# Five early mask exponentials, part buffers that share their memory, and a new order between the third and the fourth layer of a graph network

## The chip, the cores and the metric

The kernel runs on one core of a Trainium2 chip. The metric is device time in microseconds (us) for one execution over all eight graphs. Several executions were timed, and one more was recorded by the hardware profiler; a reading of the profile stands against the time of that one execution. The engines are TensorE (PE; PEld is its weight load), VectorE (DVE), ScalarE (ACT), GpSimd (POOL) and SyncE (SP), which issues the transfers. TensorE's clock has two levels here, 1.2 and 2.4 GHz; the profile shows the granted share, 1.00 being 2.4 GHz.

## The reference

Eight graphs of 1024 nodes with 256 features and a 0/1 adjacency (self loops set) pass through four layers in a row, in float32:

- First layer: one-head graph attention with a leaky slope. Its logits are a query number of the row plus a key number of the column; masked logits go through softmax, times the projected features, plus the input.
- Second layer: one-head dot-product attention under the mask, an output projection, residual and layer norm.
- Third layer (an index of 0 in the code's `layer`, names ending in 2): eight heads of 32, logits plus log(clip(adjacency, 1e-8)), softmax, output projection, residual and layer norm.
- Fourth layer (`layer` 1, names ending in 3): layer norm first, eight heads, logits plus (2 adj - 1), softmax, weights times (0.25 + 0.75 adj), renormalised, output projection and residual; then a feed-forward block of 1024 with gelu.

The core of the fourth layer's weighting, cut:

```
logits = logits + (2.0 * adj - 1.0)
weights = jax.nn.softmax(logits, axis=-1)
weights = weights * (0.25 + 0.75 * adj)
weights = weights / jnp.maximum(weights.sum(axis=-1, keepdims=True), 1e-06)
```

In the kernel the exponential of a logit is multiplied by a mask value and the row's sum is divided out later, so the third layer's mask is max(adj, 1e-8) and the fourth's is (adj + 1/3) exp(2 adj - 1), the same up to a factor.

## The kernel before, in words

A loop runs over the graphs, one after the other; a graph takes about an eighth of the span. Each engine has its own hand-written list of instructions, and they meet by counting semaphores. Nodes are cut into T = 8 tiles of 128; a mask tile `mask[:, t, :]` is 128 x 1024.

**Parts.** For the third and the fourth layer, TensorE makes q and k for four heads at a time (`features_by`, L608). ScalarE writes their high bf16 part and VectorE the low part into `parts` (L201), in eight part units (`PART_UNITS`, L125; ScalarE L1073 to L1082, VectorE L1426 to L1440). `parts[0]`, heads 0 to 3, and `parts[1]`, heads 4 to 7, together fill `region_p`, whose four quarters are also the ring of probabilities `probs` (L199, RING = 4). SyncE then moves 24 pieces of each into `q_aug` and `k_aug`, three by three (L505 to L514), after which comes the row of maxima of head 1 (`max_row(1)`, L516). Its `max_row(0)` stands in between (L514).

**Heads.** `head` on each engine goes through the tiles t of head h. TensorE (L695) makes scores for a row maximum of a tile AHEAD = 12 tiles further on (L720), the scores of the tile (L709), and the product with the values of the tile LAG = 3 back (L752). VectorE takes the maxima (L1287), ScalarE the exponentials: of a VectorE tile in place in PSUM (L977), of a GpSimd tile into the ring (L981). The mask product is VectorE's from PSUM (L1273) or GpSimd's in the ring (L1552); `POOL_TILES` (L41 to L43) says which tiles are GpSimd's. At tile 2 of head 0 ScalarE waits until the transfers of heads 4 to 7 have landed, since ring slots 2 and 3 are `parts[1]` (L969 to L972). TensorE waits for the same transfers ahead of head 2 (L787). At t = 5 TensorE turns the next head's maxima into a row (`rows_of_maxima`, L745), ScalarE copies it out (L999), SyncE moves it into `q_aug`. At t = 3 ScalarE copies out the sums of the head before (L1006), and SyncE moves them (L526 to L534).

**Banks.** Scores use a ring of three PSUM banks (`SCORE_BANKS`); when the maxima are over, VectorE tiles from the 54th on use another of four (`LATE_BANKS`, L90). The inverse row sums of four heads are taken by VectorE (L1224), spread over the partitions by TensorE (`spread`, L638; at `SPREAD_AT` = head 6, tile 6 for the first four heads, after head 7 for the others) and multiplied in (`normalize_heads`, L1226). After that come the output products (L617): o for heads 0 to 6 in two halves, z for head 7, one for each tile.

**The fourth layer's mask.** ScalarE's `adjacency_exp` (L956) makes exp(2 adj - 1) of a mask tile, 128 x 1024, into one of two slots of `mask_exp`; VectorE's `make_mask3` (L1253) combines it with the mask tile in place, when the third layer's head 7 is done with that tile. Two exponentials go into head 5 and two into head 7 (`EARLY_EXPS`, L101), three masks into head 7 (`EARLY_MASKS`, L102). Exponentials 4 and 5 and masks 3 to 5 follow head 7, exponentials 6 and 7 stand between the norm rounds, masks 6 and 7 in the fourth layer's first part units. `mask_exp` is also the memory of `k_diff`, GpSimd's difference of key halves (L1545).

**The passage.** At the third layer's end the nodes are normed in four quarters, and each twice: k = 0 for the layer norm of the third layer, k = 1 for the one that opens the fourth. `NORM_ORDER` (L156) is the common order of rounds on VectorE (sums and variances), GpSimd (L1562, L1568) and ScalarE (L1108). Between its rounds ScalarE empties the next graph's first steps: transposes of x (`next_turn`), the key row (`next_key`), the projected values (`next_values`). On TensorE these are `next_keys` (L798), which waits for all emptyings ahead of the key product on both ScalarE and VectorE (L804), and `next_values` (L812), four tiles there and two in either half of the fourth layer's part features (L867). `LINEAR` (L110) lists these units in order and so sets the PSUM bank of each (`bank_of`).

## Time and profile before

| what | value |
|---|---|
| median of 3 runs | 4634.57 us (4631.34 to 4640.51) |
| the profiled execution, its own time | 4639.11 us |
| its span, first to last instruction | 4637.3 us |
| mean granted clock of TensorE | 0.949 |
| busy: PE, DVE, ACT, POOL | 4155.8, 2909.7, 2173.9, 1880.1 us |

Busy is the sum of an engine's instructions and says nothing of what waits for what. That is read from the list of waits (the idle time of an engine before a line, and what ended it), from windows of the span, and from the timeline, in which instructions of a kind that follow each other are one row. Times in a timeline are from the start of the span; the third graph lies between about 1204 and 1774 us.

### The profile page before, as it was taken

The numbers are of one execution on the slowest core, as the hardware profiler recorded it, in microseconds if no ns is written. First come the engines' busy times: TensorE is split into PE (matmuls) and PEld (weight loads), VectorE is DVE, ScalarE is ACT, GpSimd is POOL, SyncE is SP. The second block draws the span as 40 slices with busy tenths as digits, with TensorE's granted clock in tenths as the row PEclk, the third lists the DMA queues.
The fourth block names the chain that finished last, engine by engine and source line by source line (L and its number), as shares of the span: only waits on it lengthen the run. The fifth ranks groups of instructions, "written<-read, shape, count | busy, mean of one in ns | idle before, by whom it ended". The sixth has DMA issues, their size and how long they took to land.

```text
span 4637.3 us, 70037 instructions
## 1 busy us (share of the span) xinstructions
PE 4155.8 (90%) x21296; PEld 2246.0 (48%) x21296; DVE 2909.7 (63%) x5220; ACT 2173.9 (47%) x3846; POOL 1880.1 (41%) x1035
## 2 busy tenths in 40 slices
PE   7897998979989799898998889988899888998899
PEld 5534465334754347443474334744347443474435
DVE  3686636866468664686546865467655676457773
ACT  3364533655336553365533555245552455434553
POOL 1173601746026460264503645036540365404562
PEclk9999998999989999899998999989999899999999
DMA  3201102011020110201111011110111101111010
GB/s 108 69 9 29 45 20 64 9 31 43 24 60 9 31 43 29 57 8 31 43 30 55 8 32 42 33 53 7 32 44 35 49 7 33 43 39 45 6 34 12
DMA packets 97521, 162.47 MB, mean 35 GB/s; under 512 B 24672, under 2 KB 48736, under 8 KB 97120
## 3 DMA queue, kind: packets, MB, share of 16 engines
q1 hardware_dynamic: 97120, 157.59, 11.7%
q8 instruction: 195, 3.19, 0.3%
q14 instruction: 206, 1.69, 0.1%
HBM read 83.25 MB, written 8.39 MB: 20 GB/s over the span
## 4 chain that ended last, share of the span: by engine, by line
PE 41%; POOL 27%; issue 21%; DVE 6%; SPq 2%; ACT 2%; DMA 1%; POOLq 0%; DVEq 0%; ACTq 0%
POOL region_p L1552 23%; PE ps L604 9%; PE ps L612 8%; PE ps L674 7%; PE ps L846 4%; PE ps L759 4%; PE ps L738 3%; SPq L511 2%; PE ps L663 2%; PE ps L710 2%; POOL rstd L1562 1%; POOL y L1617 1%; DMA region_k<-region_p 1%; DVE region_p L1324 1%; PE ps L583 1%
## 5 line engine op out<-in xcount | busy, mean ns | idle before, releaser
L1552 POOL TENSOR_TENSOR region_p<-region_p,mask 128x1024 f32<-128x1024 f32 x608 | 1443.0, 2390 | 571.1 <-ACT region_p L981 571.1
L759 PE MATMUL ps<-region_p,shelf 128*64 128x512 f32 x4096 | 1110.1, 622 | 20.8 <-POOL region_p L1552 14.5
L1287 DVE TENSOR_REDUCE row_max_bf<-ps 128x1 bf16<-128x1024 f32 x832 | 1015.7, 1223 | 179.4 <-PE ps L738 165.1
L981 ACT ACTIVATE region_p<-ps 128x512 f32<-128x512 f32 x1216 | 661.7, 595 | 556.1 <-PE ps L710 417.9
L710 PE MATMUL ps<-region_q,region_k 97*64 97x512 bf16 x4096 | 689.4, 394 | 160.0 <-ACT region_p L981 120.5
L1273 DVE TENSOR_TENSOR region_p<-ps,mask 128x512 f32<-128x512 f32 x832 | 532.3, 681 | 244.4 <-ACT ps L977 244.3
L738 PE MATMUL ps<-region_k,region_q 96*64 96x512 bf16 x3712 | 590.2, 389 | 14.6 <-DVE row_max_bf L1283 14.6
L1562 POOL TENSOR_TENSOR rstd<-var_eps,minus_half 128x2 f32<-128x2 f32 (+1 forms) x160 | 119.8, 749 | 1076.7 <-DVE var_eps L1206 1076.7
L977 ACT ACTIVATE ps<-ps 128x512 f32<-128x512 f32 x832 | 447.9, 581 | 186.4 <-PE ps L710 178.7
L710 PEld LDWEIGHTS ps<-region_q,region_k 97*64 97x64 bf16 x4096 | 243.7, 111 | 557.2 <-DVE region_p L1273 155.8
L738 PEld LDWEIGHTS ps<-region_k,region_q 96*64 96x64 bf16 x3712 | 205.1, 111 | 464.6 <-issue 425.0
L759 PEld LDWEIGHTS ps<-region_p,shelf 128*64 128x64 f32 x4096 | 294.8, 140 | 214.6 <-issue 73.7
L612 PE MATMUL ps<-y_t,wf 128*128 128x512 f32 x512 | 237.4, 624 | 36.7 <-DVE y_t L1181 32.2
L1581 POOL TENSOR_SCALAR region_p<-mask 128x1024 f32<-128x1024 f32 x64 | 72.3, 1130 | 474.6 <-PE ps L663 455.9
L612 PE MATMUL ps<-y_t,w_q 128*128 128x512 f32 x384 | 188.1, 631 | 58.0 <-DVE y_t L1181 17.5
L1064 ACT ACTIVATE region_p<-region_p,neg_top 128x1024 f32<-128x1024 f32 x64 | 73.5, 1148 | 350.8 <-DVE neg_top L1401 350.8
L846 PE MATMUL ps<-y_t,region_q 128*128 128x512 f32 x512 | 229.7, 594 | 6.4 <-DVE shelf L1379 6.4
L674 PE MATMUL ps<-values,region_k 128*128 128x256 f32 x1024 | 232.4, 382 | 0.0
L674 PE MATMUL ps<-shelf,region_k 128*128 128x256 f32 x1024 | 231.6, 379 | 0.0
L1283 DVE CUSTOM_DVE_ANT_0 lead<-lead,ps 128x512 bf16<-128x512 bf16 x192 | 124.5, 685 | 134.2 <-ACT lead L992 133.1
L674 PEld LDWEIGHTS ps<-values,region_k 128*128 128x128 f32 x1024 | 191.8, 192 | 24.2
L674 PEld LDWEIGHTS ps<-shelf,region_k 128*128 128x128 f32 x1024 | 189.6, 190 | 23.1
(164 smaller groups left out, 5146.2 us busy)
## 6 DMA issues: line engine op xcount, KB each, us to landing
mask<-in_adj SPq DMA_DIRECT2D x64, 512.0 KB, 7.3
mask<-in_adj_t SPq DMA_DIRECT2D x64, 512.0 KB, 3.5
region_q<-region_p SPq DMA_DIRECT2D x384, 64.0 KB, 2.0
region_k<-region_p SPq DMA_DIRECT2D x384, 64.0 KB, 2.0
y_t<-o_raw SPq DMA_DIRECT2D x224, 64.0 KB
x_in<-in_x SPq DMA_DIRECT2D x9, 1024.0 KB, 5.9
result<-y SPq DMA_DIRECT2D x32, 256.0 KB, 2.1
sums<-o_raw SPq DMA_DIRECT2D x224, 2.0 KB
```

Source lines behind the costliest of these rows:

```text
L604: last = nc.tensor.matmul(ps[:, bank, j * D:(j + 1) * D], lhs(c, t), rhs[:, c, :], start=(c == 0), stop=(c == tiles - 1))
L612: last = nc.tensor.matmul(ps[:, bank, :], weight[:, c, m * P:(m + 1) * P], y_t[:, c, half * HALF:(half + 1) * HALF], start=(c == 0), stop= ...
L674: last = nc.tensor.matmul(ps[:, 6 + (t - 1) % 2, 0:D], probs_t[:, (t - 1) % 2, k, :], (values0, values)[layer][:, k, :], start=(k == 0), s ...
L710: last = nc.tensor.matmul(ps[64 * m:64 * m + 64, BANKS["scores", h, t, c], :], k_aug[0:AUG, h, t * P + 64 * m:t * P + 64 * m + 64], q_aug[ ...
L738: last = nc.tensor.matmul(ps[64 * m:64 * m + 64, pair_of(n, t) + c, :], q_aug[0:AUG - 1, n, t * P + 64 * m:t * P + 64 * m + 64], keys, sta ...
L759: last = nc.tensor.matmul(ps[64 * c:64 * c + 64, VALUE_BANK, :], values_and_one, probs[:, t % RING, c * HALF:(c + 1) * HALF], start=(t == ...
L846: last = nc.tensor.matmul(ps[:, 2 * (t % 2) + n, :], q_t[:, c, t * P:(t + 1) * P], y_t[:, c, n * HALF:(n + 1) * HALF], start=(c == 0), sto ...
L977: nc.scalar.activation(scores_t, scores_t, ACT.Exp, scale=DK ** -0.5).then_inc(exp_done, 1)
L981: nc.scalar.activation(probs[:, t % RING, c * HALF:(c + 1) * HALF], scores_t, ACT.Exp, scale=DK ** -0.5).then_inc(exp_done, 1)
L1273: nc.vector.tensor_tensor(probs[:, t % RING, cut], ps[:, BANKS["scores", h, t, c], :], mask[:, t, cut], ALU.mult).then_inc(masked_dve, 1)
L1287: nc.vector.tensor_reduce(row_max_bf[i][:, t:t + 1], flat[:, pair_of(h[1], t) * HALF:(pair_of(h[1], t) + 2) * HALF], AX.X, ALU.max)\
L1552: nc.gpsimd.tensor_tensor(p, p, mask[:, t, :], ALU.mult).then_inc(masked_pool, 1)
```

## The change

`parts[1]` moves from the ring into the two slots of `mask_exp`, and ScalarE's wait at tile 2 of head 0 goes. `k_diff` gets memory of its own. The exponentials get eight places (`exp_slots`): 0 and 1 in `mask_exp`, 2 in the key row, 3 and 4 in the projected values of the first layer, 5 to 7 in `mask_exp` again. Exponentials 0 to 4 go one each into heads 2 to 6 of the third layer, 5 and 6 behind head 7, 7 into the fourth layer's part units; masks 0 and 1 are made in head 7, 2 to 4 behind it, 5 to 7 in the part units. ScalarE waits for all masks ahead of the first unit of `parts[1]`, and for three, four and five masks ahead of the key row and the values. GpSimd has four tiles in head 6 and three in head 7, which were four and four; the first spread and its normalisation come a tile sooner; late banks begin a tile sooner. The norm rounds are all k = 0, then all k = 1. The eight value products follow the key product in a row, and the key product waits for ScalarE's emptying of x's last transpose alone. The output products begin with banks 2 and 3.

```diff
-POOL_TILES[H - 2] = (0, 2, 4, 5)
-POOL_TILES[H - 1] = (1, 3, 4, 6)
+POOL_TILES[H - 2] = (0, 2, 4, 6)
+POOL_TILES[H - 1] = (0, 3, 6)
...
-SPREAD_AT = (H - 2, 6)
+SPREAD_AT = (H - 2, 5)
...
-        late = (item[0] == "scores" and item[1] * T + item[2] >= H * T - AHEAD + 2
+        late = (item[0] == "scores" and item[1] * T + item[2] >= H * T - AHEAD + 1
...
-EARLY_EXPS = {H - 3: {1: 0, 4: 1}, H - 1: {4: 2, 6: 3}}
-EARLY_MASKS = {2: 0, 4: 1, 5: 2}
+EARLY_EXPS = {2: {3: 0}, 3: {3: 1}, 4: {3: 2}, 5: {3: 3}, 6: {2: 4}}
+EARLY_MASKS = {2: 0, 4: 1}
...
-    ("x_t", range(4), "A"), ("key0", range(2), "A"), ("proj0", range(4), "A"),
-    ("y3_t", range(2), "AD"), ("proj0", range(4, 6), "A"), ("q3.0", range(1), "D"), ("k3.0", range(1), "D"),
-    ("y3_t", range(2, 4), "AD"), ("proj0", range(6, 8), "A"), ("q3.0", range(1, 2), "D"), ("k3.0", range(1, 2), "D"),
+    ("x_t", range(4), "A"), ("key0", range(2), "A"), ("proj0", range(8), "A"),
+    ("y3_t", range(2), "AD"), ("q3.0", range(1), "D"), ("k3.0", range(1), "D"),
+    ("y3_t", range(2, 4), "AD"), ("q3.0", range(1, 2), "D"), ("k3.0", range(1, 2), "D"),
...
-        return i
+        return (i + 2) % 4
...
-NORM_ORDER = [(0, 0, 0), (0, 1, 0), (0, 2, 0), (0, 0, 1), (0, 1, 1), (0, 3, 0), (0, 2, 1), (0, 3, 1),
+NORM_ORDER = [(0, 0, 0), (0, 1, 0), (0, 2, 0), (0, 3, 0), (0, 0, 1), (0, 1, 1), (0, 2, 1), (0, 3, 1),
               *((1, i, 1) for i in range(4))]
-SCALED_AFTER = {(1, 0): 0, (2, 0): 1, (0, 1): 2, (2, 1): 3}
+SCALED_AFTER = {(1, 0): 0, (2, 0): 1, (3, 0): 2, (0, 1): 3}
...
-        parts = [region_p[:, 2 * N * g:2 * N * (g + 1)].bitcast(BF16).rearrange("p (s n) -> p s n", s=4) for g in range(C)]
         mask_exp = sb("mask_exp", [P, 2, N])
+        parts = [region_p[:, 0:2 * N].bitcast(BF16).rearrange("p (s n) -> p s n", s=4),
+                 mask_exp[:, :, :].rearrange("p r n -> p (r n)").bitcast(BF16).rearrange("p (s n) -> p s n", s=4)]
...
+        k_diff = sb("k_diff", [P, 2, HALF], BF16)
+        exp_slots = [mask_exp[:, 0, :], mask_exp[:, 1, :], key_row[:, :],
+                     values0[:, 0:4, :].rearrange("p t d -> p (t d)"), values0[:, 4:8, :].rearrange("p t d -> p (t d)"),
+                     mask_exp[:, 0, :], mask_exp[:, 1, :], mask_exp[:, 0, :]]
...
-                wait_all_emptied(pe, b, "x_t", 4)
+                wait_emptied(pe, b, "x_t", 3)
...
-                        if layer:
-                            next_values(b, range(4 + 2 * half, 6 + 2 * half))
...
-                        next_values(b, range(4))
+                        next_values(b, range(T))
...
-                if t >= 2:
-                    act.wait_ge(g3_ready, b * T + t - 1)
-                nc.scalar.activation(mask_exp[:, t % 2, :], mask[:, t, :], ACT.Exp, bias=minus_ones[:, 0:1],
+                if t >= 5:
+                    act.wait_ge(g3_ready, b * T + (1, 2, 6)[t - 5])
+                nc.scalar.activation(exp_slots[t], mask[:, t, :], ACT.Exp, bias=minus_ones[:, 0:1],
...
-                    if (h, t) == (0, 2):
-
-                        for later_head in range(4, H):
-                            act.wait_ge(aug_loaded[later_head], b * AUG_COUNT + 16 * AUG_DMAS * (layer + 1))
...
-                        if layer and u in (0, 2):
-                            next_values(b, range(4 + u, 6 + u))
+                        if layer and u == 0:
+                            empty_turn(b, "y3_t", 0)
+                        if layer and u == 2:
+                            adjacency_exp(b, 7)
+                        if layer and u == 4:
+                            act.wait_ge(g3_ready, b * T + T)
...
-                            elif place == 2:
-                                adjacency_exp(b, 6)
-                                for c in range(2):
-                                    next_key(b, c)
-                            elif place in (3, 4):
+                            elif place in (2, 3):
+                                act.wait_ge(g3_ready, b * T + 3)
+                                next_key(b, place - 2)
+                            if 3 <= place < 7:
+                                act.wait_ge(g3_ready, b * T + (4 if place < 5 else 5))
                                 next_values(b, range(2 * place - 6, 2 * place - 4))
...
-                        elif t < 2:
-                            make_mask3(b, T - 2 + t)
+                        elif t < 3:
+                            make_mask3(b, 5 + t)
...
-                        if t == 6:
+                        if t == 5:
                             normalize_heads(b, layer, 0)
...
-                    if layer:
-                        pool.wait_ge(g3_ready, b * T + T)
...
-                    if layer == 0:
-                        pool.wait_ge(g_ready, b * T + T)
+                    pool.wait_ge((g_ready, g3_ready)[layer], b * T + T)
```

## Rows read from the trace of the kernel before

**Rows 1.** The waits of the whole run: engine line <- releaser: us, times, longest us.
```profile
ACT region_p L981 <- DMA region_k<-region_p: 137.7, 16, 9.1
```

**Rows 2.** Windows (us; busy us (count) PE, PEld, DVE, ACT, POOL; clock; DMA; GB/s).
```profile
1391.00:1463.00 72.00, 72.00 (x483) 28.00 (x481) 64.59 (x70) 48.19 (x91) 58.20 (x25) 1.00 0.04 11
...
1573.20:1580.40 7.20, 0.00 (x0) 0.00 (x0) 1.74 (x2) 0.00 (x0) 0.00 (x0) 0.59 0.41 99
```

**Rows 3.** Timeline of the third layer's head 0: start us, us, engine line [idle before <-releaser].
```profile
1374.13 0.64 PE L710 MATMUL ps<-region_q,region_k 97*64 97x512 bf16 x2 [7.20 <-ACT region_p L981]
...
1379.82 0.27 PE L749 MATMUL ps<-ident_bf,row_max_bf 128*8 128x128 bf16 x1
```

**Rows 4.** Timeline of the fourth layer's heads 0 and 1.
```profile
1576.99 1.86 SPq L511 DMA_DIRECT2D region_k<-region_p  x3
...
1581.13 0.64 PE L710 MATMUL ps<-region_q,region_k 97*64 97x512 bf16 x2 [7.95 <-ACT region_p L981]
...
1585.85 0.22 PE L749 MATMUL ps<-ident_bf,row_max_bf 128*8 128x128 bf16 x1
...
1591.81 0.60 PE L710 MATMUL ps<-region_q,region_k 97*64 97x512 bf16 x4
```

**Rows 5.** Timeline of the third layer's head 5 on ScalarE.
```profile
1449.40 0.59 ACT L1006 COPY o_raw<-ps 128x512 f32<-128x512 f32 x1
...
1452.93 1.15 ACT L960 ACTIVATE mask_exp<-mask,minus_ones 128x1024 f32<-128x1024 f32 x1
...
1463.93 0.59 ACT L1006 COPY o_raw<-ps 128x512 f32<-128x512 f32 x1
```

**Rows 6.** The page's DMA issues: op xcount, KB each, us to landing.
```profile
mask<-in_adj SPq DMA_DIRECT2D x64, 512.0 KB, 7.3
...
region_k<-region_p SPq DMA_DIRECT2D x384, 64.0 KB, 2.0
```

**Rows 7.** The page's costliest groups: GpSimd's mask products.
```profile
L1552 POOL TENSOR_TENSOR region_p<-region_p,mask 128x1024 f32<-128x1024 f32 x608 | 1443.0, 2390 | 571.1 <-ACT region_p L981 571.1
```

**Rows 8.** Timeline of the third layer's heads 6 and 7 and what follows.
```profile
1467.43 0.22 PE L749 MATMUL ps<-ident_bf,row_max_bf 128*8 128x128 bf16 x1
...
1473.09 0.41 PE L710 MATMUL ps<-region_q,region_k 97*64 97x512 bf16 x2 [1.52 <-DVE y_t L1232]
...
1478.95 0.59 ACT L1006 COPY o_raw<-ps 128x512 f32<-128x512 f32 x1
...
1490.61 5.39 PE L759 MATMUL ps<-region_p,shelf 128*64 128x512 f32 x12
...
1495.92 0.75 PE L625 MATMUL ps<-w_o,y_t 128*128 128x256 f32 x2
```

**Rows 9.** Timeline of the fourth layer's heads 6 and 7 and what follows.
```profile
1673.41 0.22 PE L749 MATMUL ps<-ident_bf,row_max_bf 128*8 128x128 bf16 x1
...
1686.62 0.59 ACT L1006 COPY o_raw<-ps 128x512 f32<-128x512 f32 x1
...
1692.36 0.95 DVE L1224 RECIPROCAL sums<-sums 128x128 f32<-128x128 f32 x1 [0.39 <-DMA y_t<-o_raw]
...
1695.12 2.79 PE L759 MATMUL ps<-region_p,shelf 128*64 128x512 f32 x12
...
1697.84 0.70 PE L625 MATMUL ps<-w_o,y_t 128*128 128x256 f32 x2
```

**Rows 10.** Timeline of the part features (first row: third layer) and of the passage.
```profile
1329.63 3.78 PE L612 MATMUL ps<-y_t,w_q 128*128 128x512 f32 x4 [2.10 <-DVE y_t L1178]
...
1517.42 6.63 PE L808 MATMUL ps<-region_q,key_w 128*128 128x512 f32 x8 [8.30 <-DVE y L1249]
...
1518.83 0.69 POOL L1562 TENSOR_TENSOR rstd<-var_eps,minus_half 128x2 f32<-128x2 f32 x1 [1.55 <-DVE var_eps L1206]
...
1527.71 1.09 PE L583 MATMUL ps<-ident,shelf 128*128 128x128 f32 x8 [0.17 <-ACT shelf L1108]
...
1541.11 1.98 PE L612 MATMUL ps<-y_t,w_q 128*128 128x512 f32 x4 [2.50 <-DVE y_t L1181]
```

More of the change, by code:

```diff
@@ L895, in _ @@
             wait_all_emptied(pe, 0, "key0", 2)
-            next_values(0, range(4))
-            wait_lin(pe, 0, "proj0", 3)
-            pe.sem_inc(lin_done, PLACE[("proj0", 4)] - PLACE[("proj0", 3)] - 1)
-            next_values(0, range(4, 6))
-            wait_lin(pe, 0, "proj0", 5)
-            pe.sem_inc(lin_done, PLACE[("proj0", 6)] - PLACE[("proj0", 5)] - 1)
-            next_values(0, range(6, 8))
+            next_values(0, range(T))
             wait_lin(pe, 0, "proj0", T - 1)
@@ L1100, in whole @@
                     if layer == 0:
-                        for t in (4, 5):
+                        for t in (5, 6):
                             adjacency_exp(b, t)
@@ L1116, in whole @@
                                     next_turn(b, c)
-                            elif place == 2:
-                                adjacency_exp(b, 6)
-                                for c in range(2):
-                                    next_key(b, c)
-                            elif place in (3, 4):
+                            elif place in (2, 3):
[3 more added lines that the diff above has]
+                                act.wait_ge(g3_ready, b * T + (4 if place < 5 else 5))
                                 next_values(b, range(2 * place - 6, 2 * place - 4))
-                            elif place == 5:
-                                adjacency_exp(b, 7)
-                            if (i, k) == (2, 1):
-                                empty_turn(b, ("y3_t", "h_t")[layer], 0)
+                            if layer and i == 2:
+                                empty_turn(b, "h_t", 0)
                 for i in range(2 * F):
@@ L1140, in _ @@
                 next_key(0, i)
-            for i, n in ((0, 4), (4, 2), (6, 2)):
-                next_values(0, range(i, i + n))
-                wait_emptied(act, 0, "proj0", i + n - 1)
-                after = emptied_before("proj0", i + n)[0] if i + n < T else N_ACT
-                act.sem_inc(act_emptied, after - emptied_before("proj0", i + n - 1)[0] - 1)
+            next_values(0, range(T))
+            wait_emptied(act, 0, "proj0", T - 1)
+            act.sem_inc(act_emptied, N_ACT - emptied_before("proj0", T - 1)[0] - 1)
             layer0_start(1)
@@ L1258, in make_mask3 @@
                 wait_masked(dve, b, 0, H - 1, t)
-                nc.vector.scalar_tensor_tensor(mask[:, t, :], mask[:, t, :], 1.0 / 3.0, mask_exp[:, t % 2, :],
+                nc.vector.scalar_tensor_tensor(mask[:, t, :], mask[:, t, :], 1.0 / 3.0, exp_slots[t],
                                                ALU.add, ALU.mult).then_inc(g3_ready, 1)
@@ L1423, in whole @@
                     n = "23"[layer]
+                    if layer:
+                        empty_turn("y3_t", 0)
                     for u, (g, q_or_k, half) in enumerate(PART_UNITS):
@@ L1468, in whole @@
                     if layer == 0:
-                        for t in (3, 4, 5):
+                        for t in (2, 3, 4):
                             make_mask3(b, t)
@@ L1477, in whole @@
                         part = y[:, 2 * i:2 * i + 2, :]
-                        if (at, i, k) == (0, 3, 1):
-                            empty_turn("y3_t", 0)
                         if (layer, k) != (0, 1):
```

1 line of the change is left out of this document (removed).

## The prediction, made before the changed kernel ran

> **What bounds the kernel now.** I read the waits first, then the windows, then the timeline of the third of the eight graphs, which repeats in the others. In the list of waits one line has a cause that repeats exactly: ScalarE's exponentials wait for a part transfer 16 times, 137.7 us in all [rows 1]. Sixteen is two layers times eight graphs. The windows tell two kinds of stage apart [rows 2]: over five inner heads TensorE is busy for 72.00 of 72.00 us at the full clock (2.4 GHz), so nothing outside it matters there; in a window of 7.20 us inside the fourth layer's head 0 it does nothing at all. The kernel is thus bound by TensorE in heads 1 to 5, and by waits in four places of each graph: the start of either attention layer, the end of either, and the passage from the third layer to the fourth. The change touches these and hardly anything else.
>
> **A, B: head 0 no longer waits for all transfers.** Before, the second parts lie in ring slots 2 and 3 of the probabilities, so ScalarE waits at tile 2 of head 0 until the transfers of heads 4 to 7 have landed. In the third layer TensorE then stands still for 7.20 us, and after it runs at the low clock: from there to the transpose of the maxima it takes 5.69 us [rows 3]. In the fourth layer it is 7.95 us, and 4.72 us to the same transpose [rows 4]. With these parts in the mask exponentials' memory the wait goes. TensorE's own wait for the same transfers stands before head 2, some 25 us further on, long after they have landed.
> How much comes back? At least the stall itself: 7.2 and 7.9. At most also what the low clock costs behind it. A tile takes 14.53 us / 8 = 1.82 us at the full clock [rows 5], and what lies between the stall and the transpose is about 1.6 tiles, so 2.9 us: upper ends 7.2 + 2.8 = 10.0 and 7.95 + 1.8 = 9.8. I take A = 8.5 (the third layer is at the low clock ahead of the stall, so part of it will stay) and B = 9.3 (the fourth is at the full clock).
> What is late next? The row of maxima of head 1 is queued on SyncE behind the last part transfers. In the fourth layer the last three issues start at 1576.99 and take 1.86; with an issue of the row's own (some 0.7) and a landing of 2.0 as for the parts [rows 4, 6], it is there at 1581.6. Head 1's first scores stand at 1591.81 now; 9.3 us sooner is 1582.5. That just fits, so no loss is put down, but it caps B at 10.2.
>
> **C, D: the end of the last head.** VectorE's maxima are over, so TensorE has less to do for each tile and waits for the others. The change gives GpSimd seven tiles of heads 6 and 7 instead of eight, at 2.39 each [rows 7], and spreads the first four heads' inverse sums one tile sooner. I count from the transpose of head 7's maxima to the first output product: now 1495.92 - 1467.43 = 28.5 in the third layer [rows 8] and 1697.84 - 1673.41 = 24.4 in the fourth [rows 9].
> After: the sums of head 6 are copied out 11.5 us behind the transpose now [rows 8]; the wait of 1.52 for the first spread's normalisation shrinks by an estimated 1.2, so 10.3. The copy is 0.6, its transfers land 5.15 later (1692.36 less the copy's end at 1687.21), the reciprocal is 0.95; from its end to the last three tiles are 1.81, in which TensorE also finishes an earlier tile, so 1.1 for the spread alone; the three tiles take 2.7 at the full clock [rows 9]. Sum 20.9. GpSimd's last tile, tile 6, is done ahead of that by my count. Gains: 28.5 - 20.9 = 7.6 and 24.4 - 20.9 = 3.5.
> From the 7.6 comes off the exponential now in head 6, 1.15: there ScalarE feeds an engine without slack. C = 6.4, D = 3.5. Lower ends: in C only the low clock at the end goes, 5.39 - 2.79 = 2.6 for the same 12 instructions [rows 8, 9]; in D only the 1.5 of the spread.
>
> **F: four more exponentials in heads 2 to 5.** I cost them at nothing: head 5 now holds one of 1.15 between two copies that are 14.53 apart [rows 5], and the five-head window shows TensorE never idle. The cover is ScalarE's own idle time; if it were gone, 4 x 1.15 = 4.6 would be lost.
>
> **E: from the third layer to the fourth.** Now the key product waits 8.30 us for VectorE's last sums, then runs at the low clock; ScalarE waits for it, and the normed quarters 0 and 1, whose factors are ready, stand behind that wait in its order. The six norm rounds that the two first quarters of the normed rows need are the same six in the old order and the new; the sixth has its factors at 1518.83 + 1.0 = 1519.8 [rows 10]. In the new order the sixth is the second normed quarter: ScalarE needs 1.1 for it, so its transposes start at about 1521 and not at 1527.71, 6.6 us sooner. The key wait falls on ScalarE's copies alone, done by then. The other half gains a further 1.4, since the value emptyings leave ScalarE's list between the halves: 8.0 at the full clock.
> Against it: the value products that filled TensorE there are gone as well. Rows show both outcomes after such a gap: after 2.10 us four products took 3.78 (low clock), after 2.50 us 1.98 (full) [rows 10]. A half has eight, so a half at the low clock costs about 3.5. I take one half of two: E = 4.5, between 1.0 (both) and 8.0 (none). New waits come with it, all in ScalarE's order: the key row for three masks, the values for four and five, the last exponential for six, the second parts for all eight. Behind the first ones stand the norm quarters, behind the last the second parts, and behind those the transfers of heads 4 to 7, which nobody needs before head 2. VectorE makes masks 2 to 4 right behind the heads' normalisation, from exponentials that are done since head 6, so the first waits find them done; masks 5 to 7 (one more than now) fall between the part units, where VectorE waits for features anyway. I cost these at 0, within E's bounds. GpSimd's wait for all masks moves from ahead of its key differences, which get memory of their own, to ahead of its first tile; it was met at either place, cost 0. The other bank and the wider set of late tiles for head 6 only carry C and D; the change of the output banks makes the first x transpose wait for VectorE's sum of the third output group, under 1 us beside the norm rounds, cost 0. The Trainium skill (TensorE: Matmul & The Clock Gate, "What's actually happening") says that the throttled state is the default and activity releases it; by that rule both halves run low, E is 1.0 and the time some 28 us longer. The row at 1541.11 disagrees, the one at 1329.63 agrees.
>
> **Sum.** 8.5 + 9.3 + 6.4 + 3.5 + 4.5 = 32.2 us a graph, 258 for eight. The profiled execution took 4639.1 (span 4637.3), 4.5 above the median of 4634.6; so 4381 on its scale, 4377 on the median's.
>
> **Rivals.** (1) Head 1 waits instead of head 0: its maxima row, behind SyncE's 48 transfers, lands late. Were it as slow as the slowest loads of this queue, 7.3 [rows 6], it would be there at 1586.8, so B is 5.0, and A by the same lag some 6: 6.8 a graph less, 4431. For it: queue order; against: transfers of this size land in 2.0. Chance 0.12.
> (2) The passage does not shorten: VectorE's order, the part units' wait for all eight masks, or the clock eat it. E = 0: 4377 + 36 = 4413. Chance 0.14.
> (3) Slower: with the idle stretches gone, TensorE's clock falls within the heads. They are some 200 us of a graph; to lose 32.2 the clock would have to be 200 / 232 = 0.86 of full there; at 0.80 the heads grow by 50 us, 18 a graph net, 4777. Against: over 72 us without a gap the clock is 1.00 [rows 2], and the low levels seen stand behind idle stretches. Chance 0.03. That the wait does not really go is no rival of weight: TensorE's remaining wait for these transfers stands before head 2.
>
> **Numbers.** Forecast 0.70, rivals 0.12, 0.14, 0.03, and 0.01 for no change. With all lower ends at once a graph gains 7.2 + 7.9 + 2.6 + 1.5 + 1.0 - 4.6 = 15.6 (4510), with all upper 10.0 + 9.8 + 7.6 + 3.5 + 8.0 = 38.9 (4323). All low at once is unlikely, and rivals 1 and 2 end inside: 4320 to 4470. A measurement of this kernel can tell about 0.2% from no change; faster by more 0.96, within 0.01, slower 0.03.
>
> **What would show it.** In the profile after: no wait of ScalarE for a part transfer; some 30 us a graph less, of it about 18 ahead of head 1's end in both layers together; heads 2 to 5 still 14.5 to 14.7 apart; the stretch from head 7's transpose to the first output product near 21 in both layers; the key product right behind ScalarE's copies; the part features at either clock. Wrong if heads 1 or 2 begin with a new wait of over 2 us, if heads 2 to 5 grow by 1 us each, or if the ends of the layers stay above 24.

## The result and the profile after

| | before | after |
|---|---|---|
| median, us | 4632.95 (4 runs) | 4343.24 (4 runs, 4342.47 to 4345.42) |
| ratio, 95% interval | 1 | 0.9373 [0.9357, 0.9389] |
| profiled execution / its span, us | 4639.1 / 4637.3 | 4342.5 / 4340.7 |
| mean granted clock of TensorE | 0.949 | 0.986 |

The gain is 290 us; the forecast was 258 (4377, range 4320 to 4470). Where it came from is read by cutting each graph at rows of TensorE's timeline that stand in both traces. This table is worked out from those rows: us between two of them, mean of the first seven graphs (the last one has no next graph behind it); outside the rest, the graphs of one kernel differ by 0.5 us at most here. "T0" to "T7" are the transposes of the maxima of heads 0 to 7, "out" is the first output product. A lead product is one that makes scores for a row maximum ahead of head 0 (L738 before, L742 after). "Half 0" and "half 1" are the two halves of the nodes in the fourth layer's part features; each starts with four products with `w_q`.

| stage of a graph | before | after | gain | forecast |
|---|---|---|---|---|
| third layer: first lead product to T0 | 14.26 | 12.62 | 1.64 | none |
| third layer: T0 to T1 (term A) | 20.86 | 10.99 | 9.87 | 8.5 |
| third layer: T1 to T6 (F) | 73.03 | 72.98 | 0.05 | 0 |
| third layer: T6 to T7, T7 to out (C) | 14.58 + 28.53 | 16.32 + 20.30 | 6.49 | 6.4 |
| out to features of half 0, half 0 to half 1 (E) | 36.39 + 8.79 | 29.66 + 8.98 | 6.54 | 4.5 |
| features of half 1 to the fourth layer's first lead product, from there to T0 | 12.08 + 12.62 | 12.15 + 12.62 | -0.07 | 0 |
| fourth layer: T0 to T1 (B) | 20.03 | 10.99 | 9.04 | 9.3 |
| fourth layer: T1 to T6 (F) | 72.98 | 72.98 | 0 | 0 |
| fourth layer: T6 to T7, T7 to out (D) | 14.58 + 24.50 | 15.93 + 19.73 | 3.42 | 3.5 |
| the rest | 219.91 | 219.53 | 0.38 | 0 |
| a graph | 573.14 | 535.78 | 37.36 | 32.2 |

Eight times 37.36 is 299; the two spans differ by 296.6.

**Heads 0 and 1.** The list of waits of the changed kernel has no wait of ScalarE for a part transfer, against 137.7 us in [rows 1]. Its exponentials wait for scores alone, at most 1.5 us at a time (columns: engine, line, releaser; us in all, times, longest).

```profile
ACT region_p L973 <- PE ps L714: 380.8, 561, 1.5
```

The timeline of TensorE in the third layer's head 0, the same stretch as [rows 3], shows what is left where 7.20 us were idle: waits of 0.83 and 0.67 us, and the transposes 10.99 us apart.

```profile
1278.07 0.22 PE L753 MATMUL ps<-ident_bf,row_max_bf 128*8 128x128 bf16 x1
...
1284.40 0.41 PE L714 MATMUL ps<-region_q,region_k 97*64 97x512 bf16 x2 [0.83 <-DVE region_p L1265]
...
1287.86 0.41 PE L714 MATMUL ps<-region_q,region_k 97*64 97x512 bf16 x2 [0.67 <-DVE region_p L1265]
...
1289.06 0.22 PE L753 MATMUL ps<-ident_bf,row_max_bf 128*8 128x128 bf16 x1
```

In the fourth layer, the same stretch as [rows 4], the row of maxima of head 1 is issued by SyncE behind the last part transfers, as foreseen; head 1's first scores stand 5.95 us behind the transpose (5.96 before: 1591.81 less 1585.85) and wait for nothing; from the end of the row's issue to them it is 1.78 us. So the row was in time, if not by much.

```profile
1473.14 0.22 PE L753 MATMUL ps<-ident_bf,row_max_bf 128*8 128x128 bf16 x1
...
1476.62 0.69 SPq L506 DMA_DIRECT2D region_q<-max_rows  x1
...
1479.09 0.60 PE L714 MATMUL ps<-region_q,region_k 97*64 97x512 bf16 x4
```

**The clock.** Windows of the changed kernel (us, busy us and count of PE, PEld, DVE, ACT, POOL; granted clock; DMA; GB/s): heads 1 to 5 of the third layer, its head 0, the stretch from T6 to the output product, the features of the fourth layer's half 0, and a part of those features.

```profile
1289.06:1362.04 72.98, 72.98 (x487) 28.33 (x485) 65.60 (x71) 50.90 (x94) 58.45 (x25) 1.00 0.06 14
...
1278.07:1289.06 10.99, 8.21 (x60) 2.78 (x58) 10.28 (x17) 7.43 (x15) 9.16 (x4) 1.00 0.37 90
1362.04:1398.66 36.62, 34.37 (x228) 13.69 (x226) 29.21 (x38) 23.20 (x44) 23.60 (x10) 1.00 0.04 10
...
1428.41:1437.39 8.98, 6.26 (x16) 2.97 (x17) 4.49 (x5) 3.08 (x4) 0.00 (x0) 0.81 0.00 0
1429.20:1432.40 3.20, 3.20 (x5) 1.23 (x4) 0.02 (x1) 0.69 (x1) 0.00 (x0) 0.50 0.00 0
```

The inner heads are as full as before and at the full clock (2.4 GHz). Head 0 and the layer's end, which had low stretches in [rows 3, 8], are now at 1.00 too. Of the stages that the forecast has a term for, only the passage keeps the low level (1.2 GHz, 0.50 in the last row): in one half of two, and there in a part of the products.

**The end of the third layer.** Timelines of ScalarE (head 6) and of TensorE (to the output product), against [rows 5, 8].

```profile
1372.92 1.15 ACT L956 ACTIVATE values<-mask,minus_ones 128x1024 f32<-128x1024 f32 x1
1373.96 0.59 ACT L998 COPY o_raw<-ps 128x512 f32<-128x512 f32 x1
1387.38 0.59 ACT L998 COPY o_raw<-ps 128x512 f32<-128x512 f32 x1
```

```profile
1377.27 1.16 PE L650 MATMUL ps<-sums,sel 16*128 16x128 f32 x16 [0.19 <-DVE sums L1216]
1378.36 0.22 PE L753 MATMUL ps<-ident_bf,row_max_bf 128*8 128x128 bf16 x1
...
1381.51 0.41 PE L714 MATMUL ps<-region_q,region_k 97*64 97x512 bf16 x2 [0.23 <-DVE y_t L1224]
...
1394.85 1.16 PE L650 MATMUL ps<-sums,sel 16*128 16x128 f32 x16 [0.50 <-DVE sums L1216]
1395.94 2.80 PE L763 MATMUL ps<-region_p,shelf 128*64 128x512 f32 x12
1398.66 0.70 PE L629 MATMUL ps<-w_o,y_t 128*128 128x256 f32 x2
```

The sums of head 6 are copied 9.02 us behind the transpose (1387.38 less 1378.36; before 11.52), the wait of 1.52 for the first spread's normalisation is 0.23, and the last three tiles take 2.80 instead of 5.39. But the first spread (16 products) now stands ahead of the transpose.

**The passage.** Timeline of TensorE, against [rows 10].

```profile
1413.27 3.69 PE L812 MATMUL ps<-region_q,key_w 128*128 128x512 f32 x8 [1.23 <-ACT region_q L927]
1416.80 7.11 PE L821 MATMUL ps<-w_fc,region_q 128*128 128x257 f32 x32
1423.92 1.09 PE L587 MATMUL ps<-ident,shelf 128*128 128x128 f32 x8
1428.41 3.12 PE L616 MATMUL ps<-y_t,w_q 128*128 128x512 f32 x4 [3.40 <-ACT y_t L931]
1431.33 2.48 PE L616 MATMUL ps<-y_t,w_k 128*128 128x512 f32 x4
...
1437.39 1.98 PE L616 MATMUL ps<-y_t,w_q 128*128 128x512 f32 x4 [2.71 <-DVE y_t L1173]
```

The key product follows ScalarE's copies (a wait of 1.23 for 8.30) at the full clock (3.69 for 6.63), all 32 value products stand behind it, and half 0 begins 6.73 us sooner behind the output product. Half 0 runs partly at the low level (3.12 and 2.48 where 1.98 and 1.88 are the full clock's), half 1 does not.

### The profile page after: what moved, and what is told of

Read it like the earlier page. It is cut to its first block and busy times, and to the rows that moved or that the text cites. A ratio compares the mean times of both kernels' runs of the same rounds, so it can differ in the third digit from the quotient of the medians.

```text
span 4340.7 us, 70018 instructions
## 1 busy us (share of the span) xinstructions
PE 4041.1 (93%) x21296; PEld 2193.5 (51%) x21296; DVE 2902.9 (67%) x5252; ACT 2176.2 (50%) x3846; POOL 1828.8 (42%) x1019
## 3 DMA queue, kind: packets, MB, share of 16 engines
q1 hardware_dynamic: 97120, 157.59, 12.4%
## 5 line engine op out<-in xcount | busy, mean ns | idle before, releaser
L1544 POOL TENSOR_TENSOR region_p<-region_p,mask 128x1024 f32<-128x1024 f32 x592 | 1388.8, 2360 | 418.5 <-ACT region_p L973 416.6
L763 PE MATMUL ps<-region_p,shelf 128*64 128x512 f32 x4096 | 1052.6, 595 | 11.9 <-ACT o_raw L998 11.9
L973 ACT ACTIVATE region_p<-ps 128x512 f32<-128x512 f32 x1184 | 647.2, 595 | 381.0 <-PE ps L714 380.8
L714 PE MATMUL ps<-region_q,region_k 97*64 97x512 bf16 x4096 | 662.4, 383 | 33.1 <-DVE region_p L1265 26.5
L1265 DVE TENSOR_TENSOR region_p<-ps,mask 128x512 f32<-128x512 f32 x864 | 552.9, 682 | 99.1 <-ACT ps L969 98.9
L742 PE MATMUL ps<-region_k,region_q 96*64 96x512 bf16 x3712 | 575.3, 380 | 14.6 <-DVE row_max_bf L1275 14.6
L969 ACT ACTIVATE ps<-ps 128x512 f32<-128x512 f32 x864 | 464.7, 580 | 146.2 <-PE ps L714 137.5
L714 PEld LDWEIGHTS ps<-region_q,region_k 97*64 97x64 bf16 x4096 | 227.7, 108 | 432.4 <-DVE region_p L1265 175.9
L742 PEld LDWEIGHTS ps<-region_k,region_q 96*64 96x64 bf16 x3712 | 200.6, 109 | 449.3 <-issue 401.1
L763 PEld LDWEIGHTS ps<-region_p,shelf 128*64 128x64 f32 x4096 | 277.6, 136 | 190.9 <-issue 57.0
L616 PE MATMUL ps<-y_t,w_q 128*128 128x512 f32 x384 | 196.9, 656 | 71.7 <-ACT y_t L931 26.5
```

Of the source, the lines that this page charges most:

```text
L616: last = nc.tensor.matmul(ps[:, bank, :], weight[:, c, m * P:(m + 1) * P], y_t[:, c, half * HALF:(half + 1) * HALF], start=(c == 0), stop= ...
L714: last = nc.tensor.matmul(ps[64 * m:64 * m + 64, BANKS["scores", h, t, c], :], k_aug[0:AUG, h, t * P + 64 * m:t * P + 64 * m + 64], q_aug[ ...
L742: last = nc.tensor.matmul(ps[64 * m:64 * m + 64, pair_of(n, t) + c, :], q_aug[0:AUG - 1, n, t * P + 64 * m:t * P + 64 * m + 64], keys, sta ...
L763: last = nc.tensor.matmul(ps[64 * c:64 * c + 64, VALUE_BANK, :], values_and_one, probs[:, t % RING, c * HALF:(c + 1) * HALF], start=(t == ...
L969: nc.scalar.activation(scores_t, scores_t, ACT.Exp, scale=DK ** -0.5).then_inc(exp_done, 1)
L973: nc.scalar.activation(probs[:, t % RING, c * HALF:(c + 1) * HALF], scores_t, ACT.Exp, scale=DK ** -0.5).then_inc(exp_done, 1)
```

## The experiments

Each is the changed kernel with one edit, but for the first, which is the kernel before. Ratios are to the kernel before. In the stages, T, out and "half" are as in the table above, us a graph.

**own_parts: the removed wait alone, in the kernel before.** The second parts leave the ring: their q half lies in slot 1 of `mask_exp`, with a wait of ScalarE for all masks ahead of it, their k half in new memory. ScalarE's wait for the transfers goes; tiles, orders and early exponentials stay as before.

```diff
+q_parts = mask_exp[:, 1, :]...
+k_parts = own_parts[:, :]...
...
-                    if (h, t) == (0, 2):
-                        for later_head in range(4, H):
-                            act.wait_ge(aug_loaded[later_head], ...)
```

> The kernel before with one part of the change alone: the second parts leave the ring (their q half lies in slot 1 of the mask exponentials, their k half in 4 KB of new memory) and ScalarE's wait at tile 2 of head 0 goes; the order, the tiles and the exponentials stay as before. Theory: the two starts of the attention layers give back what they gave in the whole change, 20.85 - 10.99 = 9.9 us and 20.05 - 11.0 = 9.1 us a graph from one maxima transpose to the next, 152 us for eight graphs, perhaps 1.6 a graph more where the third layer's lead stage runs at the full clock: 4480, or 4468. Rival (the stall only moves to the row of maxima or to head 2, and the gain of the whole change came with the other parts): under 5 us a graph, above 4590.

Measured: 4469.21 us (4465.95 to 4473.8), 0.9643 [0.9629, 0.9658]: 166 us, 20.8 a graph. T0 to T1 is 10.99 and 10.98 in the two layers, which is what the changed kernel has, and the lead stage is 12.62, not 14.26. The other stages of the heads are as before, but for the fourth layer's end, which no edit touches: T7 to out is 23.55 for 24.50 (28.59 for 28.53 in the third layer). So A and B are worth 18.9 us a graph by themselves and need nothing else of the change.

**wait_back: the wait put back.** Only the wait, with the second parts where the change has them.

```diff
+                    if (h, t) == (0, 2):
+                        for later_head in range(4, H):
+                            act.wait_ge(aug_loaded[later_head], ...)
```

> The changed kernel with ScalarE's wait for the transfers of heads 4 to 7 put back at tile 2 of head 0, nothing else. Theory: both stalls return, 19 us a graph, so 4343 + 152 = 4495, and the stretch between the first two maxima transposes is 20 to 21 us again in both layers. Rival (with memory of their own the transfers would be early enough that the wait costs little, under 3 us each): below 4391.

Measured: 4501.97 us (4499.42 to 4505.43), 0.9711 [0.9696, 0.9726], 158.7 more than the changed kernel. The row of [rows 1] is back in the list of waits, and the stall in TensorE's timeline:

```profile
ACT region_p L976 <- DMA region_k<-mask_exp: 137.1, 16, 9.0
```

```profile
1336.63 0.64 PE L714 MATMUL ps<-region_q,region_k 97*64 97x512 bf16 x2 [7.78 <-ACT region_p L976]
```

T0 to T1 is 20.31 and 20.02. From both sides the wait is worth 159 to 166 us, over half of the gain; A and B are 151 of own_parts' 166, and the rest stands in the lead stage and at the fourth layer's end.

**tail_back: the old tiles, spread, late tiles and banks at the end of a layer.**

```diff
-POOL_TILES[H - 2] = (0, 2, 4, 6)
-POOL_TILES[H - 1] = (0, 3, 6)
+POOL_TILES[H - 2] = (0, 2, 4, 5)
+POOL_TILES[H - 1] = (1, 3, 4, 6)
...
-SPREAD_AT = (H - 2, 5)
+SPREAD_AT = (H - 2, 6)
...
-        late = (... >= H * T - AHEAD + 1
+        late = (... >= H * T - AHEAD + 2
...
-        return (i + 2) % 4
+        return i
...
-                        if t == 5:
+                        if t == 6:
                             normalize_heads(b, layer, 0)
```

> The changed kernel with the end of the heads as before: GpSimd's tiles of heads 6 and 7, the place of the first spread and its normalisation, the first late tile, the order of the output banks. The early exponentials and masks stay as changed. Theory: the two ends lose what they gained, 6.45 + 3.34 = 9.8 us a graph, less what the third mask in head 7 cost there (by the rows before, a mask of 3.39 beside GpSimd and the low clock behind it, some 3 in the third layer): 6.8 to 9.8, so 4398 to 4421. Rival (the ends gained by the exponentials and masks leaving head 7, and the tiles and the spread are worth nothing): within 10 us of 4343.

Measured: 4404.39 us (4396.91 to 4414.2), 0.9504 [0.9487, 0.9521], 61 more. T6 to out is 40.31 in the third layer and 37.70 in the fourth, against 36.62 and 35.66: 3.7 of C's 6.5 and 2.0 of D's 3.4 go back, the other 2.8 and 1.4 stay, though head 7 has its old tiles. In the third layer the two exponentials and a mask have left head 7, and the last twelve products take 2.79, not 5.39; that their leaving did this was not tried by itself. In the fourth layer the 1.4 is the clock. The wait of 1.52 for the first spread's normalisation is back, as before, but the second group of value products behind it is at the low level in the kernel before (first row) and at the full clock here (second row), here in six graphs of the first seven:

```profile
1682.00 1.92 PE L759 MATMUL ps<-region_p,shelf 128*64 128x512 f32 x4
```

```profile
1590.88 1.02 PE L763 MATMUL ps<-region_p,shelf 128*64 128x512 f32 x4
```

A further 1.6 was lost in the second half's features (13.77 for 12.15), which the edit does not touch: the clock.

**spread_back: only the spread and its normalisation one tile later.**

```diff
-SPREAD_AT = (H - 2, 5)
+SPREAD_AT = (H - 2, 6)
...
-                        if t == 5:
+                        if t == 6:
                             normalize_heads(b, layer, 0)
```

> The changed kernel with only the spreading of heads 0 to 3 and their normalisation put back to one tile later (score tile 6 of head 6 and of head 7 instead of 5). Theory (the two new pairs of tiles carry the tail, not the tile at which the spreading stands): 1 us a graph at most, 4343 to 4351 us. Rival (the spreading held up the end of head 7): 3 to 4 us in each of 8 graphs, 4367 to 4375.

Measured: 4338.79 us (4337.34 to 4344.42), 0.9362 [0.9349, 0.9375]: the same or slightly faster, below either figure. The timelines of TensorE in the fourth layer, the changed kernel first, then this one:

```profile
1560.96 1.16 PE L650 MATMUL ps<-sums,sel 16*128 16x128 f32 x16 [0.19 <-DVE sums L1216]
1562.05 0.22 PE L753 MATMUL ps<-ident_bf,row_max_bf 128*8 128x128 bf16 x1
...
1565.20 0.41 PE L714 MATMUL ps<-region_q,region_k 97*64 97x512 bf16 x2 [0.23 <-DVE y_t L1224]
...
1581.78 0.70 PE L629 MATMUL ps<-w_o,y_t 128*128 128x256 f32 x2
```

```profile
1562.30 0.22 PE L753 MATMUL ps<-ident_bf,row_max_bf 128*8 128x128 bf16 x1
...
1563.86 1.16 PE L650 MATMUL ps<-sums,sel 16*128 16x128 f32 x16
1564.95 0.62 PE L714 MATMUL ps<-region_q,region_k 97*64 97x512 bf16 x4
...
1582.44 0.70 PE L629 MATMUL ps<-w_o,y_t 128*128 128x256 f32 x2
```

Here the spread waits for nothing, and neither do the scores behind it: the wait of 1.52 is gone although the spread stands where it stood before. From T6 to T7 the layer gains 1.35, from T7 to out it loses 0.41: 0.94 net in either layer. So in the changed kernel the earlier spread costs 0.94, and the other edits together earn 7.4 and 4.4 at the two ends, more than C and D. Of these 1.9 us a graph the time shows 0.6, since the passage up to the fourth layer's lead, the third layer's lead stage and the rest were 0.5, 0.2 and 0.7 longer in this trace.

**key_wait_back, order_back, order_and_key_back: the passage, one edit and both.**

```diff
-                wait_emptied(pe, b, "x_t", 3)
+                wait_all_emptied(pe, b, "x_t", 4)
```

```diff
-NORM_ORDER = [(0, 0, 0), (0, 1, 0), (0, 2, 0), (0, 3, 0), (0, 0, 1), (0, 1, 1), ...
+NORM_ORDER = [(0, 0, 0), (0, 1, 0), (0, 2, 0), (0, 0, 1), (0, 1, 1), (0, 3, 0), ...
...
-SCALED_AFTER = {(1, 0): 0, (2, 0): 1, (3, 0): 2, (0, 1): 3}
+SCALED_AFTER = {(1, 0): 0, (2, 0): 1, (0, 1): 2, (2, 1): 3}
```

> The changed kernel with TensorE's key product waiting for VectorE's emptyings again, as before, beside ScalarE's. Theory: in the new order VectorE's last sum is over 1.4 us after the x transposes are emptied, so the key product starts at most 1.5 us later, ScalarE has the next norm round to do meanwhile, and the time stays: 4343 within 4 us. Rival (the key row's wait is what the passage gained by): 6.5 us a graph come back, 4395.

> The changed kernel with the old order of the layer-norm products at the third layer's end and the new wait of the key row (ScalarE's two copies alone). Theory (the order and the wait are substitutes: in either case the key row has to go in before the fourth part's normalisation is waited for): the key row runs right behind the copies though the order is old, and only the half's own turn is late, by some 2 us a graph: about 4359 us (4350 to 4368), 0.3 to 0.5% over the changed kernel's 4341 to 4343. Rival one (order and wait add independently, half of the 6.5 us of the passage each): 4369. Rival two (the order alone carries the passage): 4395.

> The changed kernel with both the old order of the norm products and the old wait of the key row (all four copies). Theory: the whole gain of the passage between the layers goes back, 6.5 us in each of 8 graphs: 4343 + 52 = 4395 us (4383 to 4402), though the key wait put back alone cost nothing (4341) and the order put back alone should cost some 16. Rival (the passage was shortened by something else, such as the earlier end of head 7 or the clock): under 4365.

Measured: the old key wait alone 4340.98 us (4339.32 to 4343.85), no change; the old order alone 4374.21 (4373.77 to 4375.5), 31 more; both 4424.42 (4421.65 to 4424.82), 81 more. The theory of substitutes has its form borne out (0 and 31 apart, 81 together) and both its sizes wrong. The traces say why. TensorE with the old key wait alone, with the old order alone, then with both:

```profile
1418.95 5.39 PE L812 MATMUL ps<-region_q,key_w 128*128 128x512 f32 x8 [2.75 <-DVE y L1241]
...
1433.98 1.98 PE L616 MATMUL ps<-y_t,w_q 128*128 128x512 f32 x4 [1.82 <-ACT y_t L931]
```

```profile
1424.74 3.69 PE L812 MATMUL ps<-region_q,key_w 128*128 128x512 f32 x8 [1.23 <-ACT region_q L927]
1430.66 7.22 PE L821 MATMUL ps<-w_fc,region_q 128*128 128x257 f32 x32 [2.23 <-DVE y L1241]
```

```profile
1443.19 6.70 PE L812 MATMUL ps<-region_q,key_w 128*128 128x512 f32 x8 [7.61 <-DVE y L1241]
1449.72 7.11 PE L821 MATMUL ps<-w_fc,region_q 128*128 128x257 f32 x32
```

The old key wait alone is not free: the key product waits 2.75 us instead of 1.23, starts 1.5 later and takes the low stretch (5.39 for 3.69). But half 0 then waits 1.82 us for ScalarE instead of 3.40 and runs at the full clock, so half 1 begins no later than in the changed kernel (out to half 1 is 38.30 for 38.64). With the old order alone the key product goes in early as in the changed kernel, but the value products behind it wait 2.23 us for the same VectorE instruction, the sum of the fourth output group, that held the key product before: the wait has moved one step on, and half 0 begins 3.1 us later. It is the order that brings this sum forward: the product that waits for it starts 16.12 us behind the first output product in the new order (key_wait_back) and 20.53 in the old (order_back). With both undone the key product starts 20.99 us behind the first output product (14.61 in the changed kernel) and runs at the low level, 3.0 more. And the passage comes out longer than before (39.43 to half 0 against 36.39): the edit keeps another move of the change, all 32 value products ahead of the transposes where before 16 were. Sixteen more products are 3.6 us at the full clock (half of 7.11), about what is lost; this move was not undone by itself.

**exp_early: the fifth exponential in head 5 instead of head 6.**

```diff
-EARLY_EXPS = {2: {3: 0}, 3: {3: 1}, 4: {3: 2}, 5: {3: 3}, 6: {2: 4}}
+EARLY_EXPS = {2: {3: 0}, 3: {3: 1}, 4: {3: 2}, 5: {1: 3, 4: 4}}
```

> The changed kernel with the fifth early exponential made in head 5 instead of head 6, in the same buffer. Theory: head 6 gets back the 0.84 us by which the copy of its values waited (15.37 against 14.53 us a head) and head 5 has the room: 0.84 us in each of 8 graphs, 4343 - 7 = 4336 us (4332 to 4340). Rival (ScalarE in head 5 has no such room with two exponentials, and the delay only moves a head ahead): 4343 (4340 to 4348).

Measured: 4344.53 us (4344.12 to 4344.76), 0.9374 [0.9361, 0.9387], no change. T6 to T7 falls by 0.39, head 5 does not grow, and the stage called the rest is 0.42 longer in this trace. The exponential in head 6 thus costs TensorE 0.39, not the 0.84 by which ScalarE's copy is late, and the time does not show even that.

**turn_early, masks_early, all_three: what is late next in the passage.** In the changed kernel half 0 waits 3.40 us for ScalarE's half of y, half 1 2.71 us for VectorE's. The first edit lets ScalarE empty its part right behind the norm row it needs, the second lets VectorE make masks 5 and 6 ahead of the part units; the third kernel has both, and the exponential of exp_early. It was run first, the two single moves after it.

```diff
-                        if layer and u == 0:
-                            empty_turn(b, "y3_t", 0)
...
-                            if layer and i == 2:
-                                empty_turn(b, "h_t", 0)
+                            if (i, k) == (2, 1):
+                                empty_turn(b, ("y3_t", "h_t")[layer], 0)
```

```diff
+                        for t in (5, 6):
+                            make_mask3(b, t)
...
-                        elif t < 3:
-                            make_mask3(b, 5 + t)
+                        elif t == 2:
+                            make_mask3(b, 7)
```

> The changed kernel with one move: ScalarE empties the next layer's first half of y right behind the norm row that it needs, not after the rows of the other half and the value copies. Theory (ScalarE's copy ends the last wait ahead of the first half's features, 3.40 us by the trace): 2 to 3 us in each of 8 graphs, 4343 - 16 to 24 = 4319 to 4327 us; most of what the three moves together gave (4317.6). Rival (the masks made earlier gave it): 4340 to 4345.

> The changed kernel with one move: VectorE makes masks 5 and 6 of the third layer ahead of the part units, not between them. Theory (VectorE's masks stand ahead of its copy of y that the second half's features wait for): 1.2 us in each of 8 graphs, 4343 - 10 = 4333 us (4329 to 4338). Rival (moved ahead, they delay the second-half statistics and nothing is gained): 4343 to 4350.

> The changed kernel with three small moves: the fifth early exponential in head 5 instead of head 6; ScalarE empties the next layer's first half of y directly behind the norm row that it needs, not after the remaining rows; VectorE makes the last masks ahead of the part units. Theory: 0.84 + up to 2 + 1.2 us in each of 8 graphs, if each stays on the chain of waits: 4343 - 32 = 4311 us (4311 to 4330). Rival (the passage is then bounded by the next wait, on VectorE's copy of the other half, and the masks weren't on the path): 4336 to 4343.

Measured: turn_early 4337.56 us (4334.05 to 4339.81), 6 less; masks_early 4343.46 (4339.16 to 4347.8), no change; all_three 4317.57 (4317.02 to 4320.72), 26 less, 0.9318 [0.9305, 0.9331]. Three moves worth 6, 0 and 0 apart are worth 26 together. That lies in the theory's range, while the single moves gave less than theirs: turn_early lies between theory and rival, masks_early at its rival's figure. TensorE's timeline in turn_early, masks_early and all_three, in this order:

```profile
1424.96 1.98 PE L616 MATMUL ps<-y_t,w_q 128*128 128x512 f32 x4 [2.33 <-ACT y_t L931]
...
1432.32 2.48 PE L616 MATMUL ps<-y_t,w_q 128*128 128x512 f32 x4 [2.78 <-DVE y_t L1171]
1434.59 3.12 PE L616 MATMUL ps<-y_t,w_k 128*128 128x512 f32 x4
```

```profile
1430.78 2.90 PE L616 MATMUL ps<-y_t,w_q 128*128 128x512 f32 x4 [3.31 <-ACT y_t L931]
1433.47 2.71 PE L616 MATMUL ps<-y_t,w_k 128*128 128x512 f32 x4
...
1438.63 1.98 PE L616 MATMUL ps<-y_t,w_q 128*128 128x512 f32 x4 [1.58 <-DVE y_t L1173]
...
1450.76 0.41 PE L742 MATMUL ps<-k_diff,region_q 96*64 96x512 bf16 x2 [1.57 <-POOL k_diff L1539]
...
1451.75 3.39 PE L608 MATMUL ps<-w_v,y_t 128*128 128x256 f32 x8
```

```profile
1422.66 1.98 PE L616 MATMUL ps<-y_t,w_q 128*128 128x512 f32 x4 [2.42 <-ACT y_t L931]
...
1428.81 1.98 PE L616 MATMUL ps<-y_t,w_q 128*128 128x512 f32 x4 [1.58 <-DVE y_t L1171]
```

Shortening one wait did not remove the low stretch. In turn_early it passed from half 0 to half 1, in six graphs of the first seven. In masks_early half 0 kept it whole (2.90 and 2.71, as much as 3.12 and 2.48 in the changed kernel); the 1.1 us gained at half 1's wait were lost again to a second low stretch, here in the first value products of the fourth layer (3.39 for 1.99). With both waits shorter the whole passage is at the full clock, and out to half 1 takes 34.83 instead of 38.64.

**all_four: these moves with the spread one tile later.**

> The kernel of the three small moves (4317.6 us) with the spreading of heads 0 to 3 and their normalisation put back to one tile later (score tile 6 instead of 5), which alone gave 4338.8 against 4343.2. Theory (in its trace the ends of both layers are 0.94 us shorter each, and what it lost in the passage was a stretch at the lower clock, which the three moves prevent): 2 x 0.94 us in each of 8 graphs, 4318 - 15 = 4303 us (4300 to 4310). Rival (the spreading's gain is given back behind it here too): 4313 to 4320.

Measured: 4312.20 us (4311.43 to 4315.13), 0.9308 [0.9295, 0.9320]: between the two, nearly at the rival's 4313 and outside the theory's range. Both ends of a layer are shorter as expected (T6 to out 35.30 and 34.72), but half 0 is at the low level again:

```profile
1419.05 3.59 PE L616 MATMUL ps<-y_t,w_q 128*128 128x512 f32 x4 [2.34 <-ACT y_t L931]
```

From half 0 to half 1 it takes 7.77 for all_three's 6.15, so 1.6 of the 1.9 gained at the ends is lost there. It is the fastest kernel of the study, 31 us under the changed one.

## The prediction, step by step

The stages gained 5.2 us a graph more than forecast: 2.0 of it is E's, 1.6 the lead stage's, which has no term, 1.4 A's, and small differences make up the rest.

**A, B (8.5 and 9.3 forecast; 9.87 and 9.04).** The mechanism was right, and own_parts and wait_back show it from both sides. A was mis-sized: I left some of the low clock in the third layer's head 0, because the stretch ahead of the stall was at the low level. All of it went, so the upper end of 10.0 nearly came about.

**The lead stage (not in the sum; 1.64).** Before, its first eight value products ran low; the timeline of the kernel before has, with 1.99 for the next eight:

```profile
1345.69 3.64 PE L604 MATMUL ps<-w_v,y_t 128*128 128x256 f32 x8
1350.25 1.99 PE L604 MATMUL ps<-w_v,y_t 128*128 128x256 f32 x8
```

They stand ahead of the removed wait, so no step of mine reached them. In own_parts the stage is 12.62, while in wait_back three graphs of seven have 14.26 to 14.30 and four 12.62. What decides it was not settled.

**C, D (6.4 and 3.5; 6.49 and 3.42).** The sums came out right, but several of their terms did not, and that the errors cancel is in part luck. I had the earlier spread take 1.2 off the wait of 1.52 and put the move of its 16 products at nothing. They now stand ahead of the transpose: T6 to T7 grows by 1.35 through them in either layer, and the stretch behind shrinks further than I had it, to 20.30 and 19.73 instead of 20.9. spread_back shows that the wait goes without the earlier spread, and that the earlier spread costs 0.94 net. The exponential in head 6 was put at 1.15 and took 0.39. In the fourth layer 1.4 of the gain was a low stretch behind the wait (tail_back), which no step of mine names. Which of the other edits took the 1.52 away (the bank, the tiles or the wider set of late tiles) was not tried one by one.

**E (4.5; 6.54).** The steps on the waits held: half 0 begins 6.73 sooner (6.6 forecast), and the order of halves gives the 1.4 more where half 0 is at the full clock: turn_early and key_wait_back have 7.35 between the halves, before it was 8.79. At the full clock throughout E would be 36.39 + 8.79 - 29.66 - 7.35 = 8.2, the upper end of 8.0. The term that failed is the price of the clock: one half low, as taken, but in a part of its products only, at 8.98 - 7.35 = 1.6 us, not 3.5. That it would be one half of two was a choice between two rows and came true by luck: in all_three it is none, in turn_early the other half, in key_wait_back the key product. The Trainium skill (TensorE: Matmul & The Clock Gate, "What's actually happening") calls the throttled clock the default and activity what releases it. By that rule, taken as one that throttles behind every such wait, both halves would be low and the time 28 us longer at the forecast's price; the trace has half 1 at the full clock behind a wait of 2.71 us and disagrees with that reading. It agrees with the page's two levels: four products took 1.98 or 3.6 to 3.8 us, and the values between, as the changed kernel's 3.12, belong to stretches that change level within (clock 0.81 over the half, 0.50 in a part of it).

**F (0; 0.05).** Heads 1 to 5 are the same to 0.05 us.

**The rivals.** (1) Head 1's row did not come late: the 1.78 us from its issue to the scores sufficed. (2) The passage shortened. (3) The clock in the inner heads stayed at 1.00.

## What to carry to other kernels

Where an engine waits for a transfer only because it is to overwrite the transfer's source, other idle memory for that source removes the wait, and what comes back is the stall and the low clock behind it (10 and 9 us here for stalls of 7.2 and 8.0). If a wait is taken from a product, look at what stands behind it in the queue for the same instruction: here the value products inherited the key product's wait unless the order changed too. Where two waits follow each other closely, shortening one may pay little, so try both before giving either up.

## What was not expected of the hardware

The low level of TensorE's clock moves. At the same place, waits of 2.42 and 2.34 us were followed by 1.98 and 3.59 us for the same four products (all_three, all_four). After a wait of 1.57 eight value products, four lead products behind it, ran low (masks_early), and after one of 2.71 nothing did (the changed kernel's half 1). In the changed kernel the place is the same in all of the first seven graphs. In masks_early all seven have half 0 low; five have a second low stretch in the fourth layer's first value products (lead stage 14.26 to 14.30), and the two others have 9.15 and 9.19 between the halves (7.84 to 7.86 in the five) and a slower head 0 in both layers (T0 to T1 12.4 and 11.8 us, not 10.99). An edit elsewhere shifts it. Where one stretch came or went, it was 1.6 to 1.7 us a graph each time (half 0, half 1, the lead stage, the key product), some 13 us in all eight. Small gains in a stage next to such a wait can be neither proved nor refuted by the total time alone; the stage's own rows have to be read.
